# VectorE's and GpSimd's quad loops written out as one nested chain of conditions

## The diff under test

`loop_over_y` becomes straight code: `QUADS` (32) quads in a row, the first eight without a condition, each of the others inside an `If` that is nested in the `If` of the quad before. There is no `Fori` left in it. The number of a quad is now a Python number, so the values of the semaphore waits and the places in the rings are constants. GpSimd's two waits per slot are direct; the increments of `pool_go` behind them are gone. TensorE's and ScalarE's loops stay as they are.

```diff
-        pool_go, act_go = sem("pool_go"), sem("act_go")
+        act_go = sem("act_go")
...
         def loop_over_y(eng, quads, quad):
 
-            for n in range(Y_QUADS):
-                quad(n, n, None)
-            with eng.Fori(Y_QUADS, -(-QUADS // Y_QUADS) * Y_QUADS, Y_QUADS) as first:
-                while_below(eng, first, Y_QUADS, Y_QUADS, quads, quad)
+            def from_quad(i):
+                if i < QUADS:
+                    with eng.If(quads > i):
+                        quad(i)
+                        from_quad(i + 1)
+
+            for i in range(Y_QUADS):
+                quad(i)
+            from_quad(Y_QUADS)
...
-            def quad(i, n, first):
+            def quad(i):
                 for r in range(R):
-                    place = n * R + r
-                    if n > 0 or first is not None:
+                    place = i % Y_QUADS * R + r
+                    if i > 0:
                         pool.wait_ge(y_back[r], i * 16)
-                        pool.sem_inc(pool_go, 1)
                     pool.wait_ge(y_ok, i * (2 * R) + (2 * r + 2))
-                    pool.sem_inc(pool_go, 1)
                     pool.indirect_dma_start(
...
-            def quad(i, n, first):
+            def quad(i):
                 for r in range(R):
-                    place, y_place = n % 2 * R + r, n * R + r
+                    place, y_place = i % 2 * R + r, i % Y_QUADS * R + r
...
-                    if first is not None:
+                    if i >= Y_QUADS:
                         v.wait_ge(y_back[r], (i - Y_QUADS) * 16 + 16)
```

## The program it belongs to

```python
topk_idx = jax.lax.top_k(tmp_scores, TOP_K)[1]            # [1024, 8] of 64 experts
...
def step(y, we):
    Wg, Wu, Wd, w = we
    inter = jax.nn.silu(xf @ Wg.T) * (xf @ Wu.T)          # [1024, 176]
    return (y + inter @ Wd.T * w[:, None], None)          # w is 0 where not chosen
...
x = x + _L0_xattn_ref(_layernorm(x), ctx_2048)
x = x + _L0_ffn_ref(_layernorm(x), ...)                    # routed experts + shared expert
```

## The kernel as it stood

| what | value |
|---|---|
| time, median of 3 | 352.32 us |
| profiled execution: its own time / its span | 352.82 us / 351.0 us |
| TensorE busy | 275.0 us (78%) |
| VectorE busy | 264.4 us (75%) |
| ScalarE busy / GpSimd busy | 170.9 us (49%) / 169.3 us (48%) |
| mean granted TensorE clock, share of full | 0.941 |
| chain that ended last | PE 46%, DVE 22%, DMA 14%, issue 9%, SPq 3%, ACT 3% |

### Profiler output for the unedited kernel

One profiled execution on the slowest core, in us unless ns is written; L12 is line 12 of the kernel. 1 busy time (PEld: TensorE's weight loads), 2 busy tenths in 40 slices (PEclk: granted clock), 3 DMA queues, 4 the chain that ended last, 5 costly groups with the idle time before them and its releaser, 6 DMA issues.

```text
span 351.0 us, 7964 instructions
## 1 busy us (share of the span) xinstructions
PE 275.0 (78%) x1457; PEld 218.7 (62%) x1458; DVE 264.4 (75%) x734; ACT 170.9 (49%) x413; POOL 169.3 (48%) x179
## 2 busy tenths in 40 slices
PE   0113499878967999998988999999999799329991
PEld 0002265433746888886877888888888689217740
DVE  4999949974444888885877888888887688415996
ACT  1473555310223676664665766666676376303300
POOL 8002502317777777776567777776744233300000
PEclk9999999986996999998999999999999899957997
DMA  6999999903986768796888879868757376799203
GB/s 248 375 421 422 425 419 421 412 33 137 270 283 207 226 193 260 181 312 185 246 301 250 249 215 281 251 199 283 217 167 248 78 244 159 221 411 397 115 2 120
DMA packets 36937, 88.48 MB, mean 252 GB/s; under 512 B 6071, under 2 KB 24339, under 8 KB 33580
## 3 DMA queue, kind: packets, MB, share of 16 engines
q1 hardware_dynamic: 18524, 57.06, 45.8%
q10 hardware_dynamic: 11664, 13.98, 15.5%
q0 software_dynamic: 6720, 17.17, 13.3%
HBM read 45.47 MB, written 46.57 MB: 262 GB/s over the span
## 4 chain that ended last, share of the span: by engine, by line
PE 46%; DVE 22%; DMA 14%; issue 9%; SPq 3%; ACT 3%; DVEq 1%; POOL 0%; ACTq 0%; POOLq 0%
PE bank L1240 15%; PE bank L1279 13%; DMA d_ring<-w_down 6%; PE bank L1265 4%; DMA rows<-xs 4%; PE bank L1234 3%; PE bank L1134 3%; PE bank L1146 3%; DMA xc<-ctx_kn 2%; DVE x L1066 2%; PE bank L1295 1%; DVE x L1071 1%; DVE gtop L873 1%; SPq L432 1%; DMA ys<-early,home 1%
## 5 line engine op out<-in xcount | busy, mean ns | idle before, releaser
L580 POOL DMA_INDIRECT ys<-early,home x76 | 81.1, 1067 | 58.3 <-DVE early L1043 38.4
L1279 PE MATMUL bank<-d_ring,early_c 88*128 x304 | 82.0, 393 | 0.8 <-issue 0.7
L562 POOL DMA_INDIRECT xs<-xw,sidx x64 | 68.5, 1070 | 27.4 <-issue 27.1
L352 DVE TENSOR_TENSOR gu_lo<-early_c,gu_hi 128x704 fp32r<-128x704 f32 x79 | 69.8, 884 | 0.6 <-ACT gu_hi L348 0.6
L348 ACT ACTIVATE gu_hi<-early_c 128x704 fp32r x79 | 61.7, 782 | 3.2 <-SPq L439 3.2
L1279 PEld LDWEIGHTS bank<-d_ring,early_c 88*128 88x128 f32 x304 | 53.6, 194 | 10.1 <-issue 4.2
L1240 PE MATMUL bank<-gu_hi,r_hi 128*128 128x352 f32 x154 | 57.1, 371 | 0.9 <-DVE r_lo L358 0.9
L1240 PE MATMUL bank<-gu_hi,r_lo 128*128 128x352 f32 x154 | 50.5, 328 | 0.0
L1240 PE MATMUL bank<-gu_lo,r_hi 128*128 128x352 f32 x154 | 50.3, 327 | 0.0
L688 ACT ACTIVATE early_c<-bank 88x256 f32<-88x256 f32 x76 | 29.0, 381 | 37.8 <-PE bank L1265 36.8
L1043 DVE TENSOR_SCALAR early<-bank,rows 128x256 f32<-128x256 f32 x76 | 36.7, 482 | 7.2 <-PE bank L1279 3.9
(11 more groups left out here) (247 smaller groups left out, 339.4 us busy)
## 6 DMA issues: line engine op xcount, KB each, us to landing
xs<-rows SPq DMA_DIRECT2D x17, 1348.0 KB, 30.4
rows<-xs ACTq DMA_DIRECT2D x81, 168.5 KB
early_c<-w_gu SPq DMA_DIRECT2D x37, 352.0 KB, 4.3
d_ring<-w_down SPq DMA_DIRECT2D x36, 176.0 KB
late<-ys SPq DMA_DIRECT2D x2, 1024.0 KB, 6.9
xc<-ys SPq DMA_DIRECT2D x2, 1024.0 KB, 11.2
early<-ys SPq DMA_DIRECT2D x2, 1024.0 KB, 14.6
ys<-early,home POOLq DMA_INDIRECT x76
```

Source lines behind the costliest of these rows:

```text
L352: v.tensor_tensor(gu_lo[:, b:b + 1, :], gu_ring[:, bass.ds(nth % R, 1), :], gu_hi[:, b:b + 1, :].bitcast(fp32), ALU.subtract).then_inc(glo ...
L562: pool.indirect_dma_start(out=xs, out_offset=bass.IndirectOffsetOnAxis(ap=sidx[:, c, at:at + 1], axis=0), in_=xw[:, c, :], in_offset=None, ...
L580: pool.indirect_dma_start(out=ys, out_offset=bass.IndirectOffsetOnAxis(ap=home[:, place:place + 1], axis=0), in_=y[:, place, :], in_offset ...
L1279: ins = pe.matmul(OB[b][:, 0:H], iT[:, b, s, :], d_ring[:, place, s, :], start=(s == 0), stop=(s == 1))
```

## Expected

The prediction took VectorE's stalls at its loop's jump back and exit to lie on the chain that set the end: 4.7 and 6.9 us, together 11.6 off 352.3, give 340.7, taken as 341 us, range 337 to 347.

## On the chip

Change in run time: -2.9%.

The kernel after the change takes 341.5 us (median of 4 runs, 340.89 to 342.22) against 351.71 us before (median of 4 runs, 350.52 to 353.71): a ratio of 0.9705, 95% interval 0.9652 to 0.9757. The gain is 10.2 us.

The account below looks back on a forecast made before the run.

Parts of the forecast that it names:

- The jump back: VectorE's loop jumping back before quad 16: five slots take 16.06 us, not 11.4; written out, 4.7 us gained.
- The exit: VectorE leaving its loop after quad 19: one jump stays at about 2.11 us; it goes on near 305.5, not 312.4: 6.9 us.
- both stalls are code being brought in after a jump: VectorE's "issue" stalls, 2.23 us at the jump back, 2.11 and 6.21 at the exit, read as time to bring in code.
- GpSimd is worth nothing that can be measured: GpSimd's constants and missing increments gain nothing on the chain that set the end, since it waits for VectorE.
- The strongest way to be slower: Every condition passed starts a fetch: eleven at 2.23 us cost 24.5, less 11.6, about 365 us; slower by over 1%: 0.04.

## Afterwards

### Why the prediction was right

The kernel before lost its time where VectorE's own instruction stream jumped. With VectorE's quads alone written out the kernel took 340.7 us, as with the whole change (341.5); with GpSimd's alone written out it took 349.8 us, a ratio of 0.9971 with an interval that holds 1. With the loop and its register values kept, but its body made long enough to run in one pass, it took 340.83 us. So it is neither GpSimd nor the constants nor the loop as such, but the jump back in mid-loop and the jumps by which the loop is left.

The prediction had two terms, 4.7 us for VectorE's stall at the jump back before quad 16 and 6.9 us for its stalls at the loop's exit, and gave 341 us.

- **The jump back, 4.7 us, was too large.** It was read off five slots, 16.06 us less five times 2.28. But a slot that ends a quad, in which VectorE loads the next quad's registers (0.60 us of its sequencer each time), takes longer: 2.81 us from 273.47 to 276.28 in the kernel after. Two of the five end a quad; the same five take 12.69 us in the kernel after (263.59 to 276.28) and not 11.4, which leaves 3.4 of the 4.7 (16.06 less 12.69). Part of these are the slower matmuls behind the stall, which were counted as part of it: TensorE's granted clock fell to 0.50 (1.2 GHz) for some three microseconds in that one execution, after TensorE had been nearly dry (0.25 of 2 us busy), and stayed at full in two others with the same stall. The four slots around the jump took 13.65 us before and 9.83 after, 3.82 us gained; against those two others (11.87 and 12.19 us) only 2.0 and 2.4.
- **The exit, 6.9 us, was nearly right.** The gap between the last slot and VectorE's first step of the densest expert went from 10.44 to 4.28 us, 6.16 gained. The jump that stays took 2.82 us, not the 2.11 assumed.
- **That both stalls are code being brought in after a jump** is shown for the jump and argued for the code. With the written-out chain cut to the quads in use, so that no jump is taken at all, VectorE's stall at the end of the quads disappears and it waits for ScalarE in its place. Of the longest stall, 6.21 us, the jump by itself explains 3.39, measured with the planes of `ys` (1 MB reads that the other engines had started) kept out of the way; some 2.8 us were that traffic, which the prediction did not have in this stall. The instruction queue's packets fit: one falls into the stall at the jump back (270.9 to 273.2 us), and at the exit none is seen for three microseconds while the planes' queue takes 89% of the DMA engines' time; that they are VectorE's is not shown. The Trainium skill tells of such a stall on its page "Runtime: NRT & Kernel Launch", section "Instruction fetch mechanics": a taken branch to a target that is not among the pages held makes the engine wait for a DMA of the target's page. The traces agree as far as they go: in the packets, in a jump over one quad's code that showed no stall, and in a failing condition that jumps over eight quads' code to the loop's end, run just before, and took 0.25 us.
- **GpSimd is worth nothing that can be measured**, as predicted: written out with VectorE it adds nothing to the 340.7 us. The reason given, that it waits for VectorE, fits the profile before, in which 38.4 us of its idle time before the scatters end on VectorE's scaling.
- **The strongest way to be slower**, a fetch at each condition passed (about 365 us), did not happen: the conditions on VectorE take 43 ns.

```profile
L301 DVEq COMPARE_BRANCH  x12: 43/43/67, 189.5 to 295.9; - x12
```

The two terms as measured, 2.0 to 3.8 us and 6.2 us, make 8.2 to 10.0 of the 10.2 us by which the medians differ; the rest lies within what the runs of one kernel differ by (3.2 us between the fastest and the slowest of the kernel before). Why the clock fell behind the stall in one execution of three stays open.

### What to carry to other kernels

Look for idle time of an engine on the chain that ends on nothing ("issue" in the chain) and compare its place with the jumps in that engine's code: here two places in a run of 350 us held 8 to 10 us, while averages of busy time said nothing of them. Count the stall from the branch: what the engine still does behind it covers part. This loop, which runs two or three times with a long body, paid at its jump back and again on its way out; written out, or with a body that holds all passes, it is left by one jump. Where an engine leaves a loop just as bulk transfers begin, its code may have to wait behind them, and once that is mended the transfers themselves can be the next limit: in the run without any jump (338.7 us) the chain goes through the reading of the planes.

### What the runs showed of the hardware that was not expected

- A jump's stall depends on what else the DMA engines carry: the jump back at the loop's exit took 6.21 and 5.84 us with the planes in flight, 3.39 us with them held back and 3.32 where it had begun before them. The one in mid-loop showed as 2.0 to 2.4 us of idle time, but the sequencer branches while the engine still works on the instruction before: from the end of the branch it took 2.8 to 3.3 us in the three executions.
- The length of a jump alone does not set its price. A jump over one quad's code showed no stall, one over five quads' code took 3.0 to 3.3 us, and one over eight quads' code, to the loop's end that had run just before, 0.25 us.
- TensorE's loop, whose body holds two quads, passes its end 12 times without a stall to be seen in the windows looked at: it does so at 246.1 and 265.1 us, and TensorE is busy 9.6 to 10.0 of each 10 us there. Why is not shown. Kernel after, busy time by stretch, TensorE's first:

```profile
245.00:255.00 10.00, 10.00 (x60) 8.75 (x60) 8.64 (x22) 7.01 (x18) 7.24 (x7) 1.00 0.82 254
...
265.00:275.00 10.00, 9.61 (x57) 8.17 (x57) 8.58 (x21) 6.66 (x17) 4.01 (x5) 1.00 0.54 144
```

- The stall in mid-loop was followed by a fall of TensorE's granted clock to 0.50 in one of three executions and by none in the other two.
